# Two of the four streams' sums in an attention stage: from accumulating stores of GpSimd to a load, an addition and a store elsewhere

**Profile.** How to read it: one execution, slowest core, us unless ns; L and a number is a source line. 1 busy time by engine, 2 the same in 40 slices (tenths; PEclk the granted TensorE clock), 3 DMA queues, 4 the chain that set the end, 5 groups by cost and what they waited for, 6 DMA issues and landing times. The chain is left out here.

```text
span 4950.7 us, 113756 instructions
## 1 busy us (share of the span) xinstructions
PE 4201.5 (85%) x26286; PEld 3305.9 (67%) x26286; DVE 3016.6 (61%) x8045; ACT 1462.6 (30%) x3054; POOL 2666.7 (54%) x2995
## 2 busy tenths in 40 slices
PE   7799999987999999879999993049999996589943
PEld 6677777776777777767777772048888886544433
DVE  3366666633666666336666666866666665855587
ACT  2211111122111111221111114744444443333366
POOL 1377777713777777127777771148888885000034
PEclk9899999999999999999999996579999999989955
DMA  7688888777777777777777775879999997720367
GB/s 257 234 241 240 241 241 240 240 253 245 209 205 207 206 206 206 234 257 201 206 205 207 207 206 187 287 198 188 185 183 186 187 185 149 249 85 0 114 214 277
DMA packets 826420, 1023.56 MB, mean 207 GB/s; under 512 B 117191, under 2 KB 696838, under 8 KB 826342
## 3 DMA queue, kind: packets, MB, share of 16 engines
q1 hardware_dynamic: 474470, 512.91, 34.4%
q0 software_dynamic: 165040, 336.74, 27.6%
q10 hardware_dynamic: 186832, 173.00, 10.5%
HBM read 654.02 MB, written 368.18 MB: 206 GB/s over the span
## 5 line engine op out<-in xcount | busy, mean ns | idle before, releaser
L768 POOL DMA_INDIRECT gathered_m<-sums,numbers_m x1176 | 1125.7, 957 | 466.5 <-issue 368.4
L1203 ACT ACTIVATE hidden_m<-ps_hidden_m,bm_col 128x512 f32<-128x512 f32 x294 | 202.1, 687 | 1793.8 <-PE ps_hidden_m L1087 1793.8
L768 POOL DMA_INDIRECT gathered_m<-in_x_dram,numbers_m x588 | 563.2, 958 | 239.4 <-issue 190.3
L1097 PE MATMUL ps_msg_m<-Wm2n_sb,hidden_m 128*128 128x128 f32 x4704 | 573.4, 275 | 0.2 <-issue 0.2
L1083 PE MATMUL ps_hidden_m<-turned_m,Wm_sb 128*128 128x512 f32 x1176 | 556.8, 596 | 0.0
L1087 PE MATMUL ps_hidden_m<-turned_m,Wm_sb 128*128 128x512 f32 x1176 | 552.8, 592 | 0.0
L1097 PEld LDWEIGHTS ps_msg_m<-Wm2n_sb,hidden_m 128*128 128x128 f32 x4704 | 548.9, 192 | 0.4 <-issue 0.4
L1159 PE MATMUL ps_sum_m<-messages_m,spread_m 128*128 128x128 f32 x4410 | 540.8, 275 | 2.3 <-DVE messages_m L1287 2.3
L1297 DVE TENSOR_TENSOR window_sums_m<-ps_sum_m,bands_m 128x256 f32<-128x256 f32 (+1 forms) x882 | 405.8, 488 | 191.6 <-PE ps_sum_m L1159 175.7
L1159 PEld LDWEIGHTS ps_sum_m<-messages_m,spread_m 128*128 128x128 f32 x4410 | 515.8, 192 | 4.4 <-DVE messages_m L1287 2.9
L768 POOL DMA_INDIRECT gathered_t<-x_table,numbers_t x392 | 391.9, 1000 | 136.1 <-issue 119.5
(11 more groups left out here) (189 smaller groups left out, 7438.5 us busy)
## 6 DMA issues: line engine op xcount, KB each, us to landing
bands_m<-sums SPq DMA_DIRECT2D x441, 128.0 KB
bands_m<-sums SPq DMA_DIRECT2D x294, 192.0 KB
sums<-window_sums_m ACTq DMA_DIRECT2D x294, 192.0 KB
sums<-window_sums_m ACTq DMA_DIRECT2D x441, 128.0 KB
sums_in_u<-sums SPq DMA_DIRECT2D x98, 512.0 KB
sums<-new_sums_u POOLq DMA_DIRECT2D x98, 512.0 KB, 4.6
near_offsets_m<-near_table SPq DMA_DIRECT2D x294, 128.0 KB
bands_m<-sums SPq DMA_DIRECT2D x441, 64.0 KB
```

Source lines behind the costliest of these rows:

```text
L768: pool.indirect_dma_start(out=into, out_offset=None, in_=table, in_offset=bass.IndirectOffsetOnAxis(ap=index, axis=0)).then_inc(s["gathere ...
L1097: mm = pe.matmul(ps_msg[:, j * D:(j + 1) * D], hidden[m][:, j * P:(j + 1) * P], g.Wm2n_sb[:, m, :], start=(m == 0), stop=(m == 1))
L1203: act.activation(hidden[0][:, :], ps_hidden[0][:, :], ACT.Relu, bias=g.bm1_col[:, 0:1]).then_inc(s["hidden_ready"][0], 1)
```

**Timings so far.**

| | before |
|---|---|
| time, median of 3 | 4934.69 us (4929.21 to 4935.45) |
| the profiled execution, its time | 4952.55 us |
| its span | 4950.7 us |
| TensorE matmul busy | 4201.5 us (85%) |
| VectorE busy | 3016.6 us (61%) |
| ScalarE busy | 1462.6 us (30%) |
| GpSimd busy | 2666.7 us (54%) |
| DMA, mean over the span | 206 GB/s |

**Computes.**

```python
Q = (x @ WQ).reshape(N, H, dh)
K = (x @ WK).reshape(N, H, dh)
V = (x @ WV).reshape(N, H, dh)
Eh = (edge_attr @ WE).reshape(-1, H, dh)
score = K[src] * Q[dst] * (1.0 / np.sqrt(dh)) * Eh
s = jnp.exp(jnp.clip(jnp.sum(score, axis=-1), -5.0, 5.0))
msg = V[src] * s[:, :, None]
wV = jax.ops.segment_sum(msg, dst, num_segments=N)
Z = jax.ops.segment_sum(s, dst, num_segments=N)
h_attn = (wV / (Z[:, :, None] + ATTN_EPS)).reshape(N, D)
```

**Modification.** In the attention stage the sums of streams 0 and 1 no longer go through GpSimd. SyncE's queue loads their rows of `attn_sums` (the band) four groups behind its other loads, VectorE adds the band to the copied sums one group later than they were summed, and ScalarE's queue stores the result two groups late. Streams 2 and 3 (two and three chunks) are still accumulated by GpSimd. The three rounds of sums are put in another order, (3), (2), (0, 1), so that the returned streams lie together. SyncE's loads of a group come in another order. The addresses of windows are no longer checked at run time; the setup clamps them instead. All blocks end without GpSimd's drain. The picking of target rows is as before.

Cut to its core (the block line changes in the same way in every stage):

```diff
--- before.py
+++ after.py
@@ -95,7 +95,7 @@
 
 
 PASS_PLAN = Plan(picked=(0, 1), returned_parts=(0, 1, 2))
-ATTEND_PLAN = Plan(picked=(0, 1, 2, 3), returned_parts=())
+ATTEND_PLAN = Plan(picked=(0, 1, 2, 3), returned_parts=(0,))
...
-        block = ctx.enter_context(nc.Block())
+        block = ctx.enter_context(nc.Block(no_gpsimd_drain=True))
...
-            dve.tensor_scalar(base_rows[0:G, :], edge_rows_f[0:G, 1, 0:GROUP:P], float(g.N - WINDOW), None,
-                              ALU.min).then_inc(bases_ready, 1)
+            dve.tensor_scalar(base_rows[0:G, :], edge_rows_f[0:G, 1, 0:GROUP:P], float(g.N - WINDOW), 0.0,
+                              ALU.min, ALU.max).then_inc(bases_ready, 1)
...
-        g.bases[0:1, bass.ds((i + b * g.PAIRS) * TILES + first, n)], [eng.engine], min_val=0, max_val=g.N - WINDOW)
+        g.bases[0:1, bass.ds((i + b * g.PAIRS) * TILES + first, n)], [eng.engine], min_val=0, max_val=g.N - WINDOW,
+        skip_runtime_bounds_check_because="setup clamps every base to 0 .. N - WINDOW")
...
-def load_bands(g, s, sp, runs, i, b, table, bands, plan):
+def load_bands(g, s, sp, runs, i, b, table, band_of, plan):
 
 
     bases = load_bases(g, sp, i, b, plan.returned)
     for j in plan.returned:
         sp.wait_ge(s["scattered"][b][j], 16 * (i + runs))
         gate(g, sp)
-        sp.dma_start(bands[b][:, chunks_in_sums(b, j), :].rearrange("p c f -> p (c f)"), window_of(table, bases[j], b, j)
-                     ).then_inc(s["bands_loaded"][b], 16)
+        sp.dma_start(band_of(b, j), window_of(table, bases[j], b, j)).then_inc(s["bands_loaded"][b], 16)
...
@@ -1564,8 +1567,9 @@
         messages = [sb(f"messages{b}", [P, TILES, AT]) for b in range(2)]
         unused = sb("unused", [P, 1])
         near_offsets = [sb(f"near_offsets{b}", [P, GROUP], I16) for b in range(2)]
-        windows = [sb(f"windows{b}", [P, CHUNKS, D]) for b in range(2)]
-        target_row = [sb(f"target_row{b}", [P, CHUNKS, P]) for b in range(2)]
+        windows = [sb(f"windows{b}", [P, max(plan.pick_chunks, TILES), D]) for b in range(2)]
+        target_row = [sb(f"target_row{b}", [P, max(plan.pick_chunks, TILES), P]) for b in range(2)]
+        fetched = [sb(f"fetched{b}", [P, len(plan.fetched), D]) if plan.fetched else None for b in range(2)]
         spread = [sb(f"spread{b}", [P, CHUNKS, P]) for b in range(2)]
         window_sums = [sb(f"window_sums{b}", [P, CHUNKS, AT]) for b in range(2)]
         gathered = [[sb(f"gathered{b}0", [P, TILES, D]), windows[b][:, 0:TILES, :]] for b in range(2)]
@@ -1573,21 +1577,42 @@
         same = [spread[b][:, 0:TILES, :] for b in range(2)]
         result = [window_sums[b][:, 0:TILES, :] for b in range(2)]
 
-        rounds = ((3,), (0, 1), (2,))
-        round_at = (0, 3, 6)
+        rounds = ((3,), (2,), (0, 1))
+        first_returned = min(r for r, streams in enumerate(rounds) if streams[0] in plan.returned)
+
+        def chunks_in_round(b, r):
+            return sum(SPANS[b][j] for j in rounds[r])
+
+        def round_at(b, r):
+            return sum(chunks_in_round(b, q) for q in range(r))
 
         def place_of(b, j):
 
             r = [j in streams for streams in rounds].index(True)
             at = sum(SPANS[b][k] for k in rounds[r] if k < j)
             return r, at
+
+        def sums_at(b, j):
+            r, at = place_of(b, j)
+            return round_at(b, r) + at
+
+        bands = [sb(f"bands{b}", [P, CHUNKS - round_at(b, first_returned), AT]) for b in range(2)]
+
+        def band_of(b, j):
+            at = sums_at(b, j) - round_at(b, first_returned)
+            return bands[b][:, at:at + SPANS[b][j], :].rearrange("p c f -> p (c f)")
+
+        def window_result_of(b, j):
+            at = sums_at(b, j)
+            return g.attn_sums, window_sums[b][:, at:at + SPANS[b][j], :].rearrange("p c f -> p (c f)")
+
         ps_turn = ps("ps_turn")
         ps_target = ps("ps_target")
         ps_edge = ps("ps_edge")
         ps_query = ps("ps_query")
         ps_kv = ps("ps_kv", 1024)
         ps_sum = [ps(f"ps_sum{u}") for u in range(2)]
-        block = ctx.enter_context(nc.Block())
+        block = ctx.enter_context(nc.Block(no_gpsimd_drain=True))
 
         @block.gpsimd
         def _(pool):
@@ -1595,21 +1620,21 @@
                 at = e * TILES + j
                 return gathered[b][e][:, j, :], g.x1_table[:, :], numbers[b][:, at:at + 1]
 
+            def ends_of(b, j):
+                source, target = end(b, j, 0), end(b, j, 1)
+                if j not in plan.fetched:
+                    return [source]
+                return [source, (fetched[b][:, plan.fetched.index(j), :], *target[1:])]
+
             def result_of(b, j):
                 return g.attn_sums[:, :], targets_to[b][:, j:j + 1], result[b][:, j, :]
-
-            def window_result_of(b, j):
-                r, at = place_of(b, j)
-                at += round_at[r]
-                return g.attn_sums, window_sums[b][:, at:at + SPANS[b][j], :].rearrange("p c f -> p (c f)")
 
             in_its_form(
                 g, pool,
                 lambda eng: gather_and_scatter(g, s, eng, 0, lambda b, j: [end(b, j, 0), end(b, j, 1)],
                                                result_of, PAIRS),
                 lambda eng: gather_and_add_windows(
-                    g, s, eng, 0, lambda b, j: [end(b, j, e) for e in range(1 + (j in plan.fetched))],
-                    window_result_of, PAIRS, plan))
+                    g, s, eng, 0, ends_of, window_result_of, PAIRS, plan))
 
         @block.sync
         def _(sp):
@@ -1631,24 +1656,39 @@
                                  g.edge_attr_128[bass.ds(first + 3 * g.QUARTER, count), :]
                                  ).then_inc(s["edges_loaded"][b], 16)
 
-            def load(i, b, windowed, remain=2):
-                if windowed:
+            def general(sp):
+                def step(i, b, remain=2):
+                    load_edges(i, b, remain)
+                    load_offsets(g, s, sp, 0, i, b, g.offset_table, offsets, "same_ready")
+
+                for i in loop(sp, 0, PAIRS - 2):
+                    step(i, 0)
+                    step(i, 1)
+                for remain in (1, 0):
+                    step(PAIRS - 1 - remain, 0, remain)
+                    step(PAIRS - 1 - remain, 1, remain)
+
+            def windowed(sp):
+                def step(i, b, remain=2, with_bands=True):
+                    load_offsets(g, s, sp, 0, i, b, g.near_table, near_offsets, "target_rows_found")
+                    if with_bands:
+                        load_bands(g, s, sp, 0, *ahead(i, b, -4), g.attn_sums, band_of, plan)
                     load_windows(g, s, sp, 0, i, b, g.x1_table, windows, plan)
-                load_edges(i, b, remain)
-                if windowed:
-                    load_offsets(g, s, sp, 0, i, b, g.near_table, near_offsets, "target_rows_found")
-                else:
-                    load_offsets(g, s, sp, 0, i, b, g.offset_table, offsets, "same_ready")
-
-            def over_pairs(windowed):
-                for i in loop(sp, 0, PAIRS - 2):
-                    load(i, 0, windowed)
-                    load(i, 1, windowed)
+                    load_edges(i, b, remain)
+
+                for i in range(2):
+                    step(i, 0, with_bands=False)
+                    step(i, 1, with_bands=False)
+                for i in loop(sp, 2, PAIRS - 2):
+                    step(i, 0)
+                    step(i, 1)
                 for remain in (1, 0):
-                    load(PAIRS - 1 - remain, 0, windowed, remain)
-                    load(PAIRS - 1 - remain, 1, windowed, remain)
-
-            in_its_form(g, sp, lambda _: over_pairs(False), lambda _: over_pairs(True))
+                    step(PAIRS - 1 - remain, 0, remain)
+                    step(PAIRS - 1 - remain, 1, remain)
+                for b in range(4):
+                    load_bands(g, s, sp, 0, *ahead(PAIRS, b, -4), g.attn_sums, band_of, plan)
+
+            in_its_form(g, sp, general, windowed)
 
         @block.tensor
         def _(pe):
@@ -1806,10 +1846,18 @@
                 wait_for_scatters(s, act, b, i)
                 for r in range(3):
                     act.wait_ge(s["combined"][b], 3 * i + r + 1)
-                    cols = sum(SPANS[b][j] for j in rounds[r])
+                    at, cols = round_at(b, r), chunks_in_round(b, r)
                     copied = s["part_copied"] if r < 2 else s["result_ready"][b]
-                    act.copy(window_sums[b][:, round_at[r]:round_at[r] + cols, :].rearrange("p c f -> p (c f)"),
+                    act.copy(window_sums[b][:, at:at + cols, :].rearrange("p c f -> p (c f)"),
                              ps_sum[r % 2][:, 0:cols * AT]).then_inc(copied, 1)
+
+            def return_sums(i, b):
+                bases = load_bases(g, act, i, b, plan.returned)
+                act.wait_ge(s["bands_added"][b], i + 1)
+                gate(g, act)
```

(49 more changed lines are left out.)

**Predicted.** The prediction took GpSimd to bind the attention stage, with DMA engines and TensorE the next limits. A round of 8.5 us saves 41 us: 4935 - 41 = 4894 us, 8 in 10 between 4868 and 4932.

**After the run.** New time over old: 1.0201, so slower.

| | before | after |
|---|---|---|
| time, median | 4935.07 us (4 runs) | 5032.90 us (4 runs, 5026.92 to 5047.78) |
| ratio, 95% interval | | 1.0201 [1.0181, 1.0221] |
| span of the profiled execution | 4950.7 us | 5025.4 us |
| start of the attention stage (TensorE's first product) | 3276.7 us | 3232.4 us |
| end of it (VectorE's first operation of the next stage) | 4183.9 us | 4266.6 us |

The length of a group is read from ScalarE's copy of keys and values, which comes once a group: 66 of them start between 3408.1 and 3992.6 us before, 58 between 3401.0 and 3995.3 us after (584.5 us / 65 and 594.3 us / 57). The kernel became slower by 98 us, 2.0%. In the two profiled executions the attention stage grew by 127 us, while all that lies ahead of it shrank by 44 us and all behind it by 8 us; the profiled execution of before was itself 18 us above its median.

A forecast was written before the change was run, and what follows sets the result against it.

The forecast's parts named there:

- GpSimd binds the stage, and two stores off it free TensorE from its wait for gathered rows: Attention stage: GpSimd sets the 8.92 us round; two stores fewer save it about 1.9 us, TensorE's 0.7 us wait nearly vanishes.
- The added work falls on engines with time to spare: Attention stage: band loads, VectorE's addition and ScalarE's two issues fall on engines with 31% and 57% of their time free.
- A round of 8.5 us, 41 us less: Attention stage: round falls from 8.92 to 8.5 us, DMA engines allowing hardly less than 8.4; 0.4 us times 98 groups.
- 5 us at the end: End of the attention stage: the last bands need load, addition and store, about 5 us more.
- The third round of sums waits behind a shorter second one, about 0.1 us: TensorE's sums in the attention stage: the third round waits behind a shorter second one, returning about 0.1 us.
- The DMA engines' work unchanged: Attention stage: one accumulation becomes a load and a store, DMA work taken as unchanged, 93% busy, 8.3 us a group.
- The way to the slow side that the prediction named: Attention stage: short-row loads and stores cost DMA engines 0.9 us a group more; round 9.2 us, kernel 4962 us; slower 0.13.
- The drains give back some 5 us: Block ends: leaving out GpSimd's drains may give back some 5 us.
- The addresses unchecked save nothing: Message passes: they don't wait for addresses, so unchecked ones save nothing there.

**Why the prediction was wrong.**

The prediction was 4894 us, faster with a chance of 0.77; measured were 5033 us, slower, and outside the range. The main cause is one wait. ScalarE issues the store that returns the sums of two groups ago in the middle of its step, and 3.5 us later, at the end of the same step, that store must have landed, since the new sums go into the buffer that it reads. Each of the two stores of a group needs 2.8 us from issue to landing (median); ScalarE stood idle 1.7 us a group for it (96.6 us in 600 us), TensorE 2.0 us for ScalarE (117.8 us in 600 us), and a group took 10.43 us where it had taken 8.99 us. With the store issued at the start of the step, and nothing else changed, the kernel took 4848.5 us; with ScalarE waiting for it only ahead of the last of its three copies, the one that overwrites what the store reads, 4872.0 us. Both are faster than the kernel before, at 4935.1 us. Some 20 us of the loss, by estimate, came with the wait in another way: behind some of these waits TensorE's granted clock fell, to 0.50 at the lowest, for some us (0.96 in the mean from 3400 to 4000 us, against 1.00 before and in both of these kernels).

Point by point:

- **GpSimd binds the stage, and two stores off it free TensorE from its wait for gathered rows: right.** TensorE's wait for them went from 41.8 us in 600 us to none, and GpSimd's share from 86 to 57%.
- **The added work falls on engines with time to spare: the step that failed.** It counted the returned store as issue time on ScalarE, which was indeed free (36% busy after). It did not ask when the store lands and who needs its buffer next, and so put that wait at nothing. Before, ScalarE's copies of the sums waited for TensorE only (10.9 us in 300 us), and for no DMA; after, they waited 46.9 us in 300 us for the returned stores. The landing lay in the loop that passes through TensorE's third round, the next projection and the copy of the edges.
- **A round of 8.5 us, 41 us less: the size comes out once that wait is gone, the reason given for it only in part.** The first steps of the stage, ahead of any return, took 8.49 us from projection to projection, and the kernel with the store issued at the start of the step 8.47 us a group. Its attention stage was 51 us shorter than that of the kernel before with only the drains and checks left out, where 41 us less 5 us at the end, 36 us, had been foreseen. But the 8.5 us had been taken from the DMA engines, which were to allow hardly less than 8.4 us; they worked 7.6 us a group, and TensorE was the nearest to its limit, 8.1 us of the 8.47. That the number is hit so closely is in part luck.
- **The third round of sums waits behind a shorter second one, about 0.1 us: no part of the loss.** The changed kernel with the three rounds in their old order took 5029.9 us, as slow as with the new one (5032.9 us).
- **The DMA engines' work unchanged: it fell.** The busy share times the length of a group was 0.93 x 8.99 = 8.4 us before, and 0.90 x 8.47 = 7.6 us with the store issued early (0.74 x 10.43 = 7.7 us in the changed kernel). The way to the slow side that the prediction named, short rows that load the DMA engines to 9.2 us a group, did not occur; it came out slow by another way.
- **The drains give back some 5 us: too small by a factor of seven.** Left out alone they saved 35 us (4900.96 against 4936.28 us). **The addresses unchecked save nothing: right**, 4899.97 us with them and 4900.96 us without.

The sum as measured: 36 us less from the drains and checks left out, 134 us more in the attention stage, together 98 us more.

**What to carry to other kernels.**

A DMA moved to an idle engine costs more than its issue: from its landing hangs the next writer of its buffer. Before such a move, find that next writer, and set the time between issue and its need against the landing time in the profile, here 1.8 us (3906.69 us, the issue, to 3908.46 us, where ScalarE was ready to copy) against 2.8 us of landing. When the gap is short, issue the store as soon as its data are ready, or wait for it only ahead of the part that is overwritten. And when no engine and no queue is near its limit in a stretch, as here with TensorE at 80% and the DMA engines at 0.74, follow the waits round until they close; the sum of the loop is the length of the round.

**What was not expected of the hardware.**

- GpSimd's drains at the ends of 13 blocks cost 35 us of 4936 us, 2.7 us each on average.
- From 3600 to 4000 us GpSimd's queue held the 16 DMA engines for 61.1% of the time before and 31.6% after, the other queues together for 31.8% and 42.5%. Times the length of a group that is 5.5 and 3.3 us for GpSimd's queue, 2.9 and 4.4 us for the others: by these differences the accumulations taken away held the DMA engines for 2.2 us a group, and the loads and stores in their place for 1.6 us.
- The same store's landing took unlike times. With ScalarE waiting only ahead of its third copy, at 0.88 of DMA, that copy began 5.0 us after the last of the two returns had been issued (3705.38 to 3710.37 us); in the changed kernel, at 0.74, the first copy began 2.7 us after (3907.53 to 3910.18 us). Over all such waits from 3400 to 4000 us the median was 5.0 us (60 waits) against 2.6 us (57 waits). The load of the DMA engines does not explain it by itself: with the store issued at the start of the step, at 0.90, the first copy began 4.8 to 5.3 us after, and never waited. The cause stays open.
- TensorE's granted clock fell and came back within a single stage. In the changed kernel, where TensorE waited 2.95 us ahead of a round of sums, it was 0.50 (1.2 GHz) from 3480 to 3485 us, and eight products took 3.62 us in place of 1.89. Before, with TensorE at 92%, it stayed at 1.00 (2.4 GHz) from 3400 to 4000 us.
